# A graph message-passing layer on one core: the prologue with two PSUM banks per counting engine and node blocks loaded in it, and message windows of 112 rows in place of 128

## The chip, the cores and the metric

The kernel runs on one core of a Trainium2 chip. The metric is the device time of one launch in microseconds (us), lower is better.

## What is computed

There are 100,000 nodes with 128 float32 features and 50,000 edges, sorted by their destination `dst`. For each edge the features of node `src` and 9 edge attributes go through five small tensor products (weights 32x32) into a message of 128 values; the messages are summed over `dst`, added to the node's own row, and each row is layer-normalised.

```
summand = _tensor_product(x[i], edge_attr, [w0, w1, w2, w3, w4])
out = jax.ops.segment_sum(summand, j, num_segments=x.shape[0])
return out / float(np.sqrt(NUM_NEIGHBORS))
...
x = _layernorm(x + _L0_gnn_ref(x, edge_index, edge_attr_9, ...), axis=-1)
```

## The kernel before, in words

**Slots.** One loop, unrolled, of slots `q`. Slot `q` works on edge tile `q` (512 edges, 98 tiles) and on node block `o = q - LAG = q - 7` (1024 nodes, 98 blocks). Each engine has a function for its share of a slot (`pool_slot`, `pe_slot`, `act_slot`, `dve_slot`, `sp_slot`) and runs the slots in order; semaphores tie the engines together. Nothing reorders the instructions: the order of each engine's queue is that of the code.

**An edge tile.** GpSimd (POOL) gathers the 512 rows of `x` by index into `xg` (four indirect DMAs, line 500), `XB - 1` = 7 tiles ahead of the slot. TensorE (PE) transposes them into `xt_ps`, ScalarE (ACT) copies them to `xts`. PE makes the coefficients `c_ps` (line 541) from the split edge attributes `ht`, in three portions; VectorE (DVE) multiplies `xts` by them in three instructions of line 687, the `product` calls for term 2, terms 0 and 1, terms 3 and 4. PE multiplies with the weights (`mt_ps`, lines 588 and 591) and transposes back; ACT copies to `mrow` and stores the tile to `msg_scratch` in HBM (line 798). `ht` comes from `harm_scratch` by a DMA for two tiles (line 295, `harmonics_in`), on SyncE's (SP's) queue.

**A node block.** Its edges lie in one contiguous stretch of `msg_scratch`. For each of 8 boundaries between 64-node halves, SP issues one DMA (line 825) of the `2 * WE` = 128 rows around the boundary's edge position into `win` (4 buffers, `WINS`). The positions are registers loaded from `lo_row` (line 814, every second slot). The block's windows are issued in slot `o + 4`, when the stores of tiles `q - 3` and `q - 4` have landed and the buffer's last reader on PE is done. POOL subtracts the block's first node (`dloc`, line 514) once the windows have landed, DVE compares with an iota into `mask` (line 729), PE multiplies `mask` with `win` into `agg_ps` (line 557). The node's own rows `xn` are loaded two blocks ahead on ACT's queue (line 768). DVE adds half of a block (`ha_y`, line 697), takes statistics (`st`, line 615), ACT normalises (line 655) and stores `out` (line 792).

**The prologue.** The positions come from a count: `dst` lies in 125 rows of 400; for each of 8 odd and 9 even boundaries PE picks by a one-hot matmul the row of `dst` in which the boundary falls (`rows_pe`, line 383), and DVE (odd, line 393) or ACT (even, line 403) counts the entries below it. All odd rows go through one PSUM bank and all even rows through another. Then DVE computes the positions (`lo_f` and on, `windows_dve`), SP stores and reloads them as `lo_row`, and a flag tells whether every side holds at most `WE` edges. With the flag at zero the fast path runs from slot 4 on, else a general one. In the given `dst`, the fullest side holds 50 edges.

Of the kernel before, what the change touches and what calls it, by code (L numbers as in the profile page):

```python
# [7 lines left out]
ALU = mybir.AluOpType  # L8
# [3 lines left out]
P = 128  # L12
# [12 lines left out]
CT = P // CN  # L25
WE = 64
NR = P if RT > 1 else WE
NP = OT * P // WN // 2
NO = 98
LAG = 7  # L30
WINS = 4
XB = 8
PE_TILES = 4
STORED = 1
ROW = P + 1
TERMS = 5
# [36 lines left out]
def build(nc, x, nodes_in, srcT, src_tail, dst, dstT, dst_tail, attrT, wall, cst, gsel, out, FORCE=0):  # L73

    ctx = ExitStack()
    with ctx:
# [44 lines left out]
        cut = sb("cut", [P, NB])  # L121
        less = sb("less", [P, DC])
        sign = sb("sign", [P, DC])
        inrow = sb("inrow", [P, NB])
# [240 lines left out]

        def row_ps(odd):

            return agg_ps[0:NO, 0:OT // 2, :] if odd else agg_ps[0:NO, OT // 2:OT, :]

        def rows_pe(pe, pairs):  # L370


            for i in pairs:
                for odd in (True, False):
                    if odd and i == NP:
                        continue
                    if odd:
                        need(pe, s_cv, i)
                    else:
                        need(pe, s_ca, i)  # L380
                    pe.wait_ge(s_sel, 1)
                    pe.wait_ge(s_iota, 1)
                    nc.tensor.matmul(row_ps(odd).rearrange("p j f -> p (j f)")[:, 0:DC + 1],
                                     sel[0:DK, i if odd else NP + i, :], dhf[0:DK, :], start=True,
                                     stop=True).then_inc(s_gr, 1)

        def count_dve(dve, pairs):
            v = nc.vector
            dve.wait_ge(s_iota, 2)
            for i in pairs:  # L390
                dve.wait_ge(s_gr, 2 * i + 1)
                rows = row_ps(True).rearrange("p j f -> p (j f)")
                v.tensor_scalar(less[0:NO, :], rows[:, 0:DC], cut[0:NO, i:i + 1], 0.0, ALU.is_lt, ALU.add,
                                accum_out=inrow[0:NO, i:i + 1])
                v.tensor_copy(full[0:NO, i:i + 1], rows[:, DC:DC + 1]).then_inc(s_cv, 1)

        def count_act(act, pairs):

            act.wait_ge(s_iota, 2)
            for i in pairs:  # L400
                act.wait_ge(s_gr, 2 * i + 2 if i < NP else 2 * NP + 1)
                rows, c = row_ps(False).rearrange("p j f -> p (j f)"), NP + i
                nc.scalar.activation(sign[0:NO, :], rows[:, 0:DC], ACT.Sign, bias=cut[0:NO, c:c + 1], scale=-1.0,
                                     accum_out=inrow[0:NO, c:c + 1])
                nc.scalar.copy(full[0:NO, c:c + 1], rows[:, DC:DC + 1]).then_inc(s_ca, 1)

        def prologue_dve(dve):
# [3 lines left out]
            v.memset(src_tab[:, E_FULL * QT:NQ * QT], 0)  # L411
            v.memset(dst_tab[:, E_FULL * QT:NQ * QT], NO_NODE).then_inc(s_tz, 1)
            v.memset(gsel_sb[:, :], 0.0)
            v.memset(ht[:, :], 0.0).then_inc(s_hz, 1)
            v.memset(win[:, 0, 0, :], -1.0).then_inc(s_pad, 1)
            v.memset(eps_sb[:, :], EPS)
# [88 lines left out]
        def pool_slot(pool, q0, s, at, nodes):  # L505
            q = q0 + s
            o = q - LAG
            if nodes and 0 <= o + 1 < NO:

                hn, w, first = (o + 1) % 2, (o + 1) % WINS, (o + 1) * OT  # L510
                need(pool, s_mask, o)
                pool.wait_ge(s_iota, 4)
                pool.wait_ge(s_win[w], 16 * NP * ((o + 1) // WINS + 1))
                nc.gpsimd.tensor_tensor(dloc[0:NR, hn, :], win[0:NR, w, :, P], node_base[0:NR, first:first + OT],  # L514
                                        ALU.subtract).then_inc(s_dl, 1)
            if q + XB - 1 < NQ:
                pool_gather(pool, q + XB - 1)

# [56 lines left out]
        def pe_slot(pe, q0, s, at, nodes):  # L575
# [92 lines left out]
        def dve_slot(dve, q0, s, at, nodes):  # L668
# [34 lines left out]
            if norm:  # L703
                ln_shift(dve, o % 2, o - 2)
            if edge:
                product(0, 2)
# [28 lines left out]
        def act_transposed(act, q0, s):  # L735
# [3 lines left out]
            nc.scalar.copy(xts[:, side(s), :], xt_ps[:, :]).then_inc(s_xtc, 1)  # L739

        def act_slot(act, q0, s, at, nodes):
            q = q0 + s
# [9 lines left out]
            if nodes and exists(at, s - LAG - 1, NO) and PE_TILES:  # L752
# [7 lines left out]
                last.then_inc(s_y, 1)  # L760
            if nodes and exists(at, s - LAG + 2, NO):

                xo = (o + 2) % WINS
                if PE_TILES:
                    need(act, s_agg, 2 * o - 2)
                if PE_TILES < OT:
                    need(act, s_yv, o - 1)
                act.dma_start(xn[:, xo * OT:(xo + 1) * OT, :].rearrange("p j d -> p (j d)"),
                              nodes_in[(o + 2) * P:(o + 3) * P, :]).then_inc(s_xn[xo], 16)
            if norm:  # L770
# [36 lines left out]
        def sp_slot(sp, q0, s, at, nodes):  # L807
# [3 lines left out]
            if nodes and exists(at, s - LAG + 3, NO):  # L811
                w = (o + 3) % WINS
                if (o + 3) % 2 == 0:
                    _, los[:] = nc.values_load_multi_w_load_instructions(  # L814
                        lo_row[0:1, (o + 3) * NP:(o + 5) * NP], engines=[mybir.EngineType.SP], min_val=0,
                        max_val=N_EDGES, skip_runtime_bounds_check_because="a sum of a histogram of N_EDGES edges")
                first = (o + 3) % 2 * NP

# [10 lines left out]
            if exists(at, s + 3, NQ) and s % 2:  # L829
                harmonics_in(sp, q + 3)  # L830
# [92 lines left out]
        def general_dve(dve):  # L923
            v = nc.vector
            v.memset(rows_y, 0.0).then_inc(s_gy, 1)
            dve.wait_ge(s_gtri, 2)
# [21 lines left out]
            def normalise(o):  # L948
# [5 lines left out]
                ln_shift(dve, 0, o)  # L954
            dve.wait_ge(s_xn[0], 32 * RT)
            normalise(0)
            with dve.Fori(1, NO) as o:
                dve.wait_ge(s_xn[0], o * (32 * RT) + 32 * RT)
                normalise(o)
# [36 lines left out]
        def _(pool):  # L996
            prologue_pool(pool)
            pool_gather(pool, 0)
            tables_pool(pool)
            for q in range(1, XB - 1):  # L1000
                pool_gather(pool, q)
# [8 lines left out]
        def _(act):  # L1010
            prologue_dma_act(act)
            high_act(act, 0)
            middle_act(act, 0)
            count_act(act, range(0, NP - 1))
            act_transposed(act, 0, 0)
            count_act(act, range(NP - 1, NP + 1))
            straight(act, act_slot, False, 0, SHARED)
# [7 lines left out]
        def _(dve):  # L1025
            prologue_dve(dve)
            count_dve(dve, range(0, NP))
            sorted_dve(dve)
            windows_dve(dve)
# [171 lines left out]
```

## Time and profile before

| | |
|---|---|
| median of 3 runs | 732.7 us (728.82 to 733.45) |
| the profiled execution | 730.76 us |
| its span, first to last instruction | 729.0 us |
| busy: PE, DVE, ACT, POOL | 614.8, 638.5, 568.3, 429.5 us |
| DMA traffic | 216.81 MB, 297 GB/s over the span |

The span is what the trace covers; 1.76 us of the execution lie outside it. The median of the runs is 1.9 us above the profiled execution. Idle time of an engine costs only where others wait for it. A row of a timeline gives the start and the length in us, the engine and the line, the operation with its output and inputs, and their number; the brackets hold the engine's idle time just before and what ended it.

### The profile page before, as it was taken

What the parts mean: (1) busy time and instruction counts of PE and PEld (TensorE: products, weight loads), DVE (VectorE), ACT (ScalarE), POOL (GpSimd) and SP (SyncE); (2) the same over time, 40 slices, a digit from 0 to 9 for tenths busy, and PEclk for the clock granted to TensorE, in tenths of its full rate; (3) what the DMA queues carried; (4) which work ended last, traced back from release to release, by engine and by line L of the source; (5) the groups of instructions that cost most, each with busy time, mean ns of one, the idle gap of its engine ahead of it and who ended that gap; (6) DMA issues with size and microseconds to landing.
All of it is one profiled execution on the core that took longest, in us unless ns stands there. A gap on an engine that the chain in (4) does not pass through costs nothing.

```text
span 729.0 us, 20787 instructions
## 1 busy us (share of the span) xinstructions
PE 614.8 (84%) x5922; PEld 283.3 (39%) x6016; DVE 638.5 (88%) x1925; ACT 568.3 (78%) x1411; POOL 429.5 (59%) x502
## 2 busy tenths in 40 slices
PE   2877699999998898899889898889889998899662
PEld 0223344444444443344344444444334443444331
DVE  4586599999999999899999999899989998999663
ACT  1444188888888888788888888888888887888766
POOL 7777876565676666666666666576656765500000
PEclk9999799999999999999999999999999999999855
DMA  6248899999999999999999999999999999999983
GB/s 197 74 118 250 271 260 327 327 336 327 324 329 330 317 322 322 310 332 330 313 337 341 321 337 321 340 309 333 328 315 329 347 318 318 327 312 288 290 251 119
DMA packets 175153, 216.81 MB, mean 297 GB/s; under 512 B 25039, under 2 KB 129396, under 8 KB 175031
## 3 DMA queue, kind: packets, MB, share of 16 engines
q10 hardware_dynamic: 42785, 129.03, 49.1%
q1 hardware_dynamic: 119702, 60.65, 31.6%
q0 software_dynamic: 12544, 25.72, 12.5%
q8 instruction: 50, 0.82, 0.5%
q14 instruction: 72, 0.59, 0.2%
HBM read 134.82 MB, written 80.41 MB: 295 GB/s over the span
## 4 chain that ended last, share of the span: by engine, by line
DVE 26%; SPq 23%; issue 19%; DMA 15%; POOL 7%; PE 6%; ACT 2%; ACTq 0%; POOLq 0%; another core or an unknown queue 0%; DVEq 0%
SPq L825 20%; DVE prod L687 10%; DMA win<-msg_scratch 8%; DVE st L615 8%; POOL xg L500 7%; DMA msg_scratch<-mrow 5%; SPq L814 3%; DVE ha_y L697 2%; PE c_ps L541 2%; ACT search_on L655 1%; PE mt_ps L588 1%; DVE rstd L640 1%; PE mt_ps L591 1%; DVE nmr L645 1%; DVE both L623 1%
## 5 line engine op out<-in xcount | busy, mean ns | idle before, releaser
L500 POOL DMA_INDIRECT xg<-x,src_tab x392 | 405.5, 1034 | 130.8 <-issue 127.3
L655 ACT ACTIVATE search_on<-ha_y,nmr,rstd 128x128 f32<-128x128 f32 x784 | 322.2, 482 | 59.8 <-DVE nmr L645 58.5
L687 DVE TENSOR_TENSOR prod<-xts,c_ps 128x1024 f32<-128x1024 f32 (+1 forms) x294 | 299.4, 1024 | 3.5 <-PE c_ps L541 3.0
L541 PE MATMUL c_ps<-ht,gsel_sb 128*128 128x512 bf16 x396 | 120.2, 385 | 66.9 <-DVE prod L687 63.6
L615 DVE BATCH_NORM_STATS2 st<-ha_y 128x6 f32<-128x128 f32 x784 | 160.7, 279 | 0.0
L557 PEld LDWEIGHTS agg_ps<-win,mask 64*64 64x64 f32 x3136 | 89.5, 138 | 79.5 <-issue 79.5
L572 PE MATMUL agg_ps<-xn,cst_sb 128*128 128x512 f32 x196 | 107.2, 630 | 12.8 <-ACT ha_y L759 12.8
L557 PE MATMUL agg_ps<-win,mask 64*64 64x128 f32 x3136 | 114.2, 285 | 0.0
L514 POOL TENSOR_TENSOR dloc<-win,node_base 128x8 f32<-128x8 f32 x98 | 20.6, 210 | 148.6 <-DMA win<-msg_scratch 146.1
L588 PE MATMUL mt_ps<-prod,w_sb 128*32 128x512 f32 x784 | 105.3, 609 | 2.4 <-DVE prod L687 2.4
L729 DVE TENSOR_TENSOR mask<-iota_f,dloc 128x512 f32<-128x512 f32 x98 | 67.4, 688 | 42.6 <-POOL dloc L514 22.1
L591 PE MATMUL mt_ps<-prod,w_sb 128*32 128x512 f32 x588 | 101.9, 595 | 0.0
L541 PEld LDWEIGHTS c_ps<-ht,gsel_sb 128*128 128x128 bf16 x490 | 32.6, 97 | 167.2 <-DVE prod L687 158.7
L697 DVE TENSOR_TENSOR ha_y<-xn,agg_ps 128x512 f32<-128x512 f32 x98 | 66.8, 681 | 4.0 <-PE agg_ps L557 4.0
L526 PE MATMUL xt_ps<-cst_sb,xg 128*128 128x128 f32 x392 | 64.0, 286 | 4.3 <-ACT mrow L782 4.3
L739 ACT COPY xts<-xt_ps 128x512 f32<-128x512 f32 x98 | 55.4, 565 | 8.5 <-PE xt_ps L526 8.5
L602 PE MATMUL xt_ps<-cst_sb,mts 128*128 128x128 f32 x392 | 59.4, 274 | 0.0
L787 ACT COPY mts<-mt_ps 128x512 f32<-128x512 f32 x98 | 57.4, 586 | 0.7 <-PE mt_ps L591 0.7
L602 PEld LDWEIGHTS xt_ps<-cst_sb,mts 128*128 128x128 f32 x392 | 49.2, 142 | 19.9 <-issue 1.5
L759 ACT COPY ha_y<-agg_ps 128x512 f32<-128x512 f32 x98 | 55.6, 567 | 1.5 <-PE agg_ps L557 1.5
L782 ACT COPY mrow<-xt_ps 128x512 f32<-128x512 f32 x98 | 56.7, 578 | 0.0
L651 ACT ACTIVATE std<-tot,eps_sb 128x8 f32<-128x8 f32 x98 | 29.4, 301 | 31.1 <-DVE tot L635 28.5
(70 smaller groups left out, 310.0 us busy)
## 6 DMA issues: line engine op xcount, KB each, us to landing
win<-msg_scratch SPq DMA_DIRECT2D x784, 64.5 KB
xn<-nodes_in ACTq DMA_DIRECT2D x98, 512.0 KB
out<-search_on ACTq DMA_DIRECT2D x98, 512.0 KB
msg_scratch<-mrow ACTq DMA_DIRECT2D x98, 258.0 KB
xg<-x,src_tab POOLq DMA_INDIRECT x392
ht<-harm_scratch SPq DMA_DIRECT2D x48, 60.0 KB
harm_scratch<-hp SPq DMA_DIRECT2D x6, 250.0 KB
harm_scratch<-hp SPq DMA_DIRECT2D x6, 200.0 KB
```

What stands on the lines that cost most here:

```text
L500: pool.indirect_dma_start(out=xg[:, b, t, :], out_offset=None, in_=x[:, :], in_offset=bass.IndirectOffsetOnAxis(ap=src_tab[:, c:c + 1], ax ...
L541: last = nc.tensor.matmul(pair[:, i, :], gsel_sb[:, c * P:(c + 1) * P], ht[:, s % WINS * QE:(s % WINS + 1) * QE], start=True, stop=True)
L557: last = nc.tensor.matmul(agg_ps[c * CN:(c + 1) * CN, j, :], mask[b * WN:b * WN + NR // RT, ho, i, :], win[b * WN:b * WN + NR // RT, w, i, ...
L572: nc.tensor.matmul(agg_ps[:, j:end, :], ident, xn[:, xo + j:xo + end, :], start=True, stop=True, skip_group_check=True)
L588: nc.tensor.matmul(mt_ps[c * MUL:(c + 1) * MUL, :], wc, prod[:, 1 - h, c, :], start=True, stop=(c == 0), tile_position=(0, c * MUL))
L591: last = nc.tensor.matmul(mt_ps[c * MUL:(c + 1) * MUL, :], w_sb[:, (1 + c) * MUL:(2 + c) * MUL], prod[:, 1 - h, 4, :], start=False, stop=T ...
L602: last = nc.tensor.transpose(m_ps[:, t * P:(t + 1) * P], mts[:, t * P:(t + 1) * P], perm)
L615: last = nc.vector.bn_stats(st[:, sl, j, :], yt[:, j, :])
L655: last = nc.scalar.activation(ot[:, j, :], yt[:, j, :], ACT.Identity, bias=nmr[:, sl, j:j + 1], scale=rstd[:, sl, j:j + 1])
L687: v.tensor_tensor(prod[:, h, c:c + n, :], xts[:, h, :].unsqueeze(1).to_broadcast([P, n, QE]), pair[:, 0:n, :], ALU.mult).then_inc(s_prod, 1)
L697: v.tensor_tensor(y[:, y1, PE_TILES:OT, :], xn[:, y1 * OT + PE_TILES:(y1 + 1) * OT, :], agg_ps[:, PE_TILES:OT, :], ALU.add).then_inc(s_yv, 1)
L825: sp.dma_start(win[:, w, i, :], rows).then_inc(s_win[w], 16)
```

## The change

- `WE` is 56. Each window is 112 rows, written to partitions 8 to 119 of `win`; the other rows of `win` keep the -1 that a memset of all four buffers writes once. The number of DMAs stays (784).
- In the count, odd rows alternate between the two banks of `agg_ps` and even rows between the two of `c_ps[1]`, so PE waits for the count before the last one instead of the last one. `less` and `sign` have two buffers. The first coefficients into `c_ps[1]` wait for ACT's last count.
- Ten matmuls on zeros (`warm_pe`) run on PE ahead of the count.
- DVE's check that `dst` is sorted comes ahead of its counts.
- The first four blocks of `xn` are loaded in the prologue from ACT's queue, ahead of ACT's counts. Later blocks are loaded three ahead in place of two, later in ACT's slot.
- POOL gathers 3 tiles ahead (`AHEAD`) in place of 7.
- SP loads the positions of four blocks at once (`OFFS`) in place of two. From slot 10 on the `ht` loads go from ACT's queue.
- In DVE's slot the product of terms 0 and 1 comes behind the statistics.

```
-WE = 64
+WE = 56
+EDGE = (P - 2 * WE) // 2
+AHEAD = 3
+OFFS = 4
+HT_ACT = 10
+WARM = 10
...
+        def row_ps(odd, i):
+            if odd:
+                bank = agg_ps[0:NO, (i % 2) * (OT // 2):(i % 2 + 1) * (OT // 2), :]
+                return bank.rearrange("p j f -> p (j f)")
+            return c_ps[1][0:NO, i % 2, :]
+        def warm_pe(pe):
+            pe.wait_ge(s_warm, 1)
+            zeros = mask[:, 0, :, :].rearrange("p j f -> p (j f)")
+            for _ in range(WARM):
+                nc.tensor.matmul(mt_ps[:, :], zeros[:, 0:P], zeros, start=True, stop=True)
...
-                        need(pe, s_cv, i)
+                        need(pe, s_cv, i - 1)
-                        need(pe, s_ca, i)
+                        need(pe, s_ca, i - 1)
...
+            v.memset(mask[:, 0, :, :], 0.0).then_inc(s_warm, 1)
-            v.memset(win[:, 0, 0, :], -1.0).then_inc(s_pad, 1)
+            v.memset(win[:, :, :, :], -1.0).then_inc(s_pad, 1)
...
-            if q + XB - 1 < NQ:
-                pool_gather(pool, q + XB - 1)
+            if q + AHEAD < NQ:
+                pool_gather(pool, q + AHEAD)
...
+                pe.wait_ge(s_ca, NP + 1)
...
+            if edge:
+                product(0, 2)
...
+            if nodes and exists(at, s - LAG + 3, NO) and o >= 1:
+                if PE_TILES:
+                    act.wait_ge(s_agg, 2 * o)
+                if PE_TILES < OT:
+                    act.wait_ge(s_yv, o)
+                nodes_act(act, o + 3)
...
+            if exists(at, s + 3, NQ) and s % 2 and q >= HT_ACT:
+                harmonics_in(act, q + 3)
...
-                if (o + 3) % 2 == 0:
+                if (o + 3) % OFFS == 0:
...
-                        sp.dma_start(win[:, w, i, :], rows).then_inc(s_win[w], 16)
+                        sp.dma_start(win[EDGE:P - EDGE, w, i, :], rows).then_inc(s_win[w], 16)
...
+            for n in range(WINS):
+                nodes_act(act, n)
```

Three places in the engines' queues show what moves. On POOL, around the branch to the fast path (`flag`), up to the first `dloc`; before:

```order
L339 IOTA node_base 128x784
L500 DMA xg<-x,src_tab 128x128 x40
L971 TENSOR_LOAD flag
L971 ISA x2
L972 COMPARE_AND_BRANCH
L500 DMA xg<-x,src_tab 128x128 x8
L514 TENSOR_TENSOR dloc<-win,node_base 128x8
```

and with the change:

```order
L345 IOTA node_base 128x784
L518 DMA xg<-x,src_tab 128x128 x24
L997 TENSOR_LOAD flag
L997 ISA x2
L998 COMPARE_AND_BRANCH
L518 DMA xg<-x,src_tab 128x128 x8
L532 TENSOR_TENSOR dloc<-win,node_base 128x8
```

With the four gathers ahead of these rows, 52 gather DMAs stood before the first `dloc`, and now 36.

On ACT, from the split of the first attribute piece to the first counts (`sign`); before:

```order
L346 ACTIVATE hp<-ha_y,cst_sb 100x512
L351 CAST hp<-ha_y 100x512
L403 ACTIVATE sign,inrow<-agg_ps,cut 98x400
L405 COPY full<-agg_ps 98x1
```

and with the change:

```order
L352 ACTIVATE hp<-ha_y,cst_sb 100x512
L357 CAST hp<-ha_y 100x512
L763 DMA xn<-nodes_in 128x1024 x4
L420 ACTIVATE sign,inrow<-c_ps,cut 98x400
L422 COPY full<-c_ps 98x1
```

Four loads of 512 KB stand ahead of the counts, and the counted rows come from `c_ps`.

On DVE, one steady slot from `ha_y` to `mask`; before:

```order
L697 TENSOR_TENSOR ha_y<-xn,agg_ps 128x512
L640 RECIPROCAL rstd<-std 128x8
L687 TENSOR_TENSOR prod<-xts,c_ps 128x512
L645 SCALAR_TENSOR_TENSOR nmr<-both,rstd 128x8
L687 TENSOR_TENSOR prod<-xts,c_ps 128x1024
L615 BN_STATS st<-ha_y 128x6 x8
L623 TENSOR_TENSOR both<-st 128x16
L624 TENSOR_TENSOR dif<-st 128x8
```

and with the change:

```order
L716 TENSOR_TENSOR ha_y<-xn,agg_ps 128x512
L659 RECIPROCAL rstd<-std 128x8
L706 TENSOR_TENSOR prod<-xts,c_ps 128x512
L664 SCALAR_TENSOR_TENSOR nmr<-both,rstd 128x8
L634 BN_STATS st<-ha_y 128x6 x8
L706 TENSOR_TENSOR prod<-xts,c_ps 128x1024
L642 TENSOR_TENSOR both<-st 128x16
L643 TENSOR_TENSOR dif<-st 128x8
```

The same instructions in number and shape; one product and the statistics have changed places.

## Rows read from the trace of the kernel before

**Rows 1.** The page: busy time by engine; shares of the chain that ended last.

```profile
PE 614.8 (84%) x5922; PEld 283.3 (39%) x6016; DVE 638.5 (88%) x1925; ACT 568.3 (78%) x1411; POOL 429.5 (59%) x502
...
DVE 26%; SPq 23%; issue 19%; DMA 15%; POOL 7%; PE 6%; ACT 2%; ACTq 0%; POOLq 0%; another core or an unknown queue 0%; DVEq 0%
```

**Rows 2.** Busy time in stretches: PE, PEld, DVE, ACT, POOL; clock, DMA share, GB/s.

```profile
20.00:40.00 20.00, 15.88 (x56) 5.27 (x58) 11.60 (x37) 8.29 (x28) 15.43 (x16) 0.93 0.24 59
60.00:80.00 20.00, 10.16 (x68) 3.80 (x68) 10.10 (x12) 4.88 (x10) 15.86 (x16) 0.87 0.94 280
500.00:600.00 100.00, 91.05 (x914) 42.16 (x923) 95.15 (x292) 85.58 (x215) 65.30 (x78) 1.00 1.02 327
```

**Rows 3.** DMA, 100 to 650 us: packets in all; SP's queue, with its share.

```profile
DMA packets 145208, 178.99 MB, mean 325 GB/s; under 512 B 20465, under 2 KB 107720, under 8 KB 145112
...
q1 hardware_dynamic: 98477, 46.35, 32.0%
```

**Rows 4.** DVE: `ha_y` of slots 8 to 98; its waits then; two steady slots.

```profile
L697 DVE TENSOR_TENSOR ha_y<-xn,agg_ps x91: 673/681/687, 85.4 to 675.7; 128x512 f32<-128x512 f32 x91
...
DVE mask L729 <- issue: 20.6, 22, 2.1
...
309.60 0.69 DVE L697 TENSOR_TENSOR ha_y<-xn,agg_ps 128x512 f32<-128x512 f32 x1
...
315.88 0.68 DVE L697 TENSOR_TENSOR ha_y<-xn,agg_ps 128x512 f32<-128x512 f32 x1
```

**Rows 5.** SP's queue: window issues at start, middle, end; the position loads.

```profile
57.50 9.65 SPq L825 DMA_DIRECT2D win<-msg_scratch  x16
...
317.45 10.91 SPq L825 DMA_DIRECT2D win<-msg_scratch  x16
...
675.14 31.30 SPq L825 DMA_DIRECT2D win<-msg_scratch  x42
...
L814 SPq TENSOR_LOAD <-lo_row x49: 976/1228/3647, 55.0 to 693.5; - x49
```

**Rows 6.** The prologue: memset, wait for `dst`, count on PE and DVE, positions.

```profile
1.98 0.91 DVE L414 MEMSET ht<- 128x1024 uint32 x1 [0.16 <-issue]
...
8.62 0.88 DVE L421 CAST dhf<-dh 126x400 f32<-126x400 int32 x1 [5.56 <-DMA dh<-dst]
...
14.04 14.37 PE L383 MATMUL agg_ps<-dhf,search_on 126*98 126x401 f32 x28 [14.04 <-DVE search_on L429]
...
25.83 0.64 DVE L393 TENSOR_SCALAR_CACHE_REDUCE less<-agg_ps,cut 98x400 f32<-98x400 f32 x1 [1.01 <-PE agg_ps L383]
...
27.56 0.63 DVE L393 TENSOR_SCALAR_CACHE_REDUCE less<-agg_ps,cut 98x400 f32<-98x400 f32 x1 [1.01 <-PE agg_ps L383]
...
28.68 1.51 PE L383 MATMUL agg_ps<-dhf,search_on 126*98 126x401 f32 x4
...
32.86 0.17 DVE L453 TENSOR_TENSOR lo_f<-inrow,full 98x8 f32<-98x8 f32 x1 [1.14 <-ACT full L405]
```

**Rows 7.** Slots 6 and 7: `dloc` on POOL, `mask` on DVE.

```profile
78.51 0.21 POOL L514 TENSOR_TENSOR dloc<-win,node_base 128x8 f32<-128x8 f32 x1
...
78.75 0.69 DVE L729 TENSOR_TENSOR mask<-iota_f,dloc 128x512 f32<-128x512 f32 x1 [9.63 <-POOL dloc L514]
...
84.51 0.69 DVE L729 TENSOR_TENSOR mask<-iota_f,dloc 128x512 f32<-128x512 f32 x1 [2.12 <-POOL dloc L514]
```

**Rows 8.** PE: the same matmul pair in slots 7 and 8.

```profile
81.78 1.91 PE L572 MATMUL agg_ps<-xn,cst_sb 128*128 128x512 f32 x2
...
89.24 1.02 PE L572 MATMUL agg_ps<-xn,cst_sb 128*128 128x512 f32 x2
```

**Rows 9.** Chain: a window's landing. POOL: a last gather. PE: transposes two slots on.

```profile
457.58 7.95 DMA win<-msg_scratch
...
312.43 1.00 POOL L500 DMA_INDIRECT xg<-x,src_tab  x1 [0.30 <-issue]
...
320.52 0.66 PE L526 MATMUL xt_ps<-cst_sb,xg 128*128 128x128 f32 x4
```

More of the change, by code:

```diff
@@ L121, in build @@
         cut = sb("cut", [P, NB])
-        less = sb("less", [P, DC])
-        sign = sb("sign", [P, DC])
+        less = sb("less", [P, 2, DC])
+        sign = sb("sign", [P, 2, DC])
         inrow = sb("inrow", [P, NB])
@@ L167, in build @@
         s_dz = sem("s_dz")
+        s_warm = sem("s_warm")
         s_tz = sem("s_tz")
@@ L364, in low_dve @@
                                     ALU.subtract).then_inc(s_hl, 1)
-        def row_ps(odd):
-            return agg_ps[0:NO, 0:OT // 2, :] if odd else agg_ps[0:NO, OT // 2:OT, :]
+        def row_ps(odd, i):
[8 more added lines that the diff above has]
+                nc.tensor.matmul(mt_ps[:, :], zeros[:, 0:P], zeros, start=True, stop=True)
         def rows_pe(pe, pairs):
@@ L377, in rows_pe @@
                     if odd:
-                        need(pe, s_cv, i)
+                        need(pe, s_cv, i - 1)
                     else:
-                        need(pe, s_ca, i)
+                        need(pe, s_ca, i - 1)
                     pe.wait_ge(s_sel, 1)
                     pe.wait_ge(s_iota, 1)
-                    nc.tensor.matmul(row_ps(odd).rearrange("p j f -> p (j f)")[:, 0:DC + 1],
+                    nc.tensor.matmul(row_ps(odd, i)[:, 0:DC + 1],
                                      sel[0:DK, i if odd else NP + i, :], dhf[0:DK, :], start=True,
@@ L391, in count_dve @@
                 dve.wait_ge(s_gr, 2 * i + 1)
-                rows = row_ps(True).rearrange("p j f -> p (j f)")
-                v.tensor_scalar(less[0:NO, :], rows[:, 0:DC], cut[0:NO, i:i + 1], 0.0, ALU.is_lt, ALU.add,
+                rows = row_ps(True, i)
+                v.tensor_scalar(less[0:NO, i % 2, :], rows[:, 0:DC], cut[0:NO, i:i + 1], 0.0, ALU.is_lt, ALU.add,
                                 accum_out=inrow[0:NO, i:i + 1])
@@ L401, in count_act @@
                 act.wait_ge(s_gr, 2 * i + 2 if i < NP else 2 * NP + 1)
-                rows, c = row_ps(False).rearrange("p j f -> p (j f)"), NP + i
-                nc.scalar.activation(sign[0:NO, :], rows[:, 0:DC], ACT.Sign, bias=cut[0:NO, c:c + 1], scale=-1.0,
+                rows, c = row_ps(False, i), NP + i
+                nc.scalar.activation(sign[0:NO, i % 2, :], rows[:, 0:DC], ACT.Sign, bias=cut[0:NO, c:c + 1], scale=-1.0,
                                      accum_out=inrow[0:NO, c:c + 1])
@@ L704, in dve_slot @@
                 ln_shift(dve, o % 2, o - 2)
-            if edge:
-                product(0, 2)
             if stats:
@@ L739, in act_transposed, with nodes_act @@
             nc.scalar.copy(xts[:, side(s), :], xt_ps[:, :]).then_inc(s_xtc, 1)
+        def nodes_act(act, n):
+            xo = n % WINS
+            act.dma_start(xn[:, xo * OT:(xo + 1) * OT, :].rearrange("p j d -> p (j d)"),
+                          nodes_in[n * P:(n + 1) * P, :]).then_inc(s_xn[xo], 16)
         def act_slot(act, q0, s, at, nodes):
@@ L760, in act_slot @@
                 last.then_inc(s_y, 1)
[L761 to L769, printed above, removed]
             if norm:
@@ L812, in sp_slot @@
                 w = (o + 3) % WINS
-                if (o + 3) % 2 == 0:
+                if (o + 3) % OFFS == 0:
                     _, los[:] = nc.values_load_multi_w_load_instructions(
-                        lo_row[0:1, (o + 3) * NP:(o + 5) * NP], engines=[mybir.EngineType.SP], min_val=0,
+                        lo_row[0:1, (o + 3) * NP:min(o + 3 + OFFS, NO) * NP], engines=[mybir.EngineType.SP], min_val=0,
                         max_val=N_EDGES, skip_runtime_bounds_check_because="a sum of a histogram of N_EDGES edges")
-                first = (o + 3) % 2 * NP
+                first = (o + 3) % OFFS * NP
                 for t in (q - 3, q - 4):
@@ L828, in sp_slot @@
                                      rows.rearrange("(t p) d -> p t d", p=WE)).then_inc(s_win[w], 16)
-            if exists(at, s + 3, NQ) and s % 2:
+            if exists(at, s + 3, NQ) and s % 2 and q < HT_ACT:
                 harmonics_in(sp, q + 3)
@@ L924, in general_dve @@
             v = nc.vector
+            dve.wait_ge(s_xn[0], 16)
             v.memset(rows_y, 0.0).then_inc(s_gy, 1)
@@ L954, in normalise @@
                 ln_shift(dve, 0, o)
-            dve.wait_ge(s_xn[0], 32 * RT)
+            dve.wait_ge(s_xn[0], 16 + 32 * RT)
             normalise(0)
             with dve.Fori(1, NO) as o:
-                dve.wait_ge(s_xn[0], o * (32 * RT) + 32 * RT)
+                dve.wait_ge(s_xn[0], o * (32 * RT) + 32 * RT + 16)
                 normalise(o)
@@ L999, in _ @@
             tables_pool(pool)
-            for q in range(1, XB - 1):
+            for q in range(1, AHEAD):
                 pool_gather(pool, q)
@@ L1013, in _ @@
             middle_act(act, 0)
-            count_act(act, range(0, NP - 1))
+            for n in range(WINS):
+                nodes_act(act, n)
+            count_act(act, range(0, NP))
             act_transposed(act, 0, 0)
-            count_act(act, range(NP - 1, NP + 1))
+            count_act(act, (NP,))
             straight(act, act_slot, False, 0, SHARED)
@@ L1026, in _ @@
             prologue_dve(dve)
+            sorted_dve(dve)
             count_dve(dve, range(0, NP))
-            sorted_dve(dve)
             windows_dve(dve)
@@ L1040, in _ @@
         def _(pe):
-            rows_pe(pe, range(0, NP - 1))
+            warm_pe(pe)
+            rows_pe(pe, range(0, NP))
             pe.wait_ge(s_cst, 16)
             pe_transpose(pe, 0, 0)
-            rows_pe(pe, range(NP - 1, NP + 1))
+            rows_pe(pe, (NP,))
             pe.wait_ge(s_wsc, 1)
```

## Prediction

> **What bounds the kernel now.** I read the busy shares first: no engine is full over the span, DVE is nearest with 88%, and the chain that ended last goes from DVE (26%) to SP's queue (23%), to the DMAs (15%) and back [rows 1]. So the middle is looked at by stretches: there the DMA engines are busy for 1.02 of the time and DVE for 0.95, PE for 0.91 [rows 2]. DVE's floor is the distance of two `ha_y` in slots without a wait: 315.88 - 309.60 = 6.28 us. From slot 8 to slot 98 (85.4 to 675.7 us) 90 slots take 590.3 us, 6.56 each; at the floor it would be 565. Of the 25 us between, DVE's wait ahead of `mask` holds 20.6 in 22 places [rows 4], and `mask` waits for `dloc`, which waits for windows. The steady part is thus a DMA rate of 6.5 us a slot, a little above a DVE rate of 6.28.
>
> SP's queue shows the same from the other side. 16 windows, those of two slots, are issued in 9.65 us at the start, 0.60 us each, but in 10.91 us in the middle, 0.68 each; and when slot 98 begins, 42 windows are still to come, where the four blocks 94 to 97 would be 32. They take 31.30 us, 0.745 each [rows 5]: a queue that is held up by the transfers ahead of it and sets the tail.
>
> The start has two bounds. The count stage goes in single file, matmul, count, matmul, through one bank per engine: a pair takes 27.56 - 25.83 = 1.73 us and DVE idles 1.01 of it [rows 6]. Then in slot 6 DVE idles 9.63 us and in slot 7 another 2.12 for `dloc` [rows 7]. There POOL is the late one: no idle stands before the first `dloc`, which comes straight behind the 52 gather DMAs queued ahead of it.
>
> **The change part by part.**
>
> *Count stage.* The first matmul starts at 14.04 us and the positions begin at 32.86: 18.8 us. With two banks PE sets the pace. Two counts' matmuls, back to back, last 1.51 us, so one costs at most 0.75; the single-file pair bounds it from above at 0.86 [rows 6]. 16 x 0.75 + the first's 0.9 + the four transposes between (0.66, [rows 9]) + ACT's last count, 0.8 with its copy if like DVE's 0.64 = 14.4 us, a gain of 4.4. The pair of 1.51 holds a start-up latency, so 0.65 each is possible (gain 6.1), and the first pairs before ran on a slow clock: the same matmul pair that takes 1.02 us takes 1.91 after an idle gap [rows 8]. I take 5.2, between 3 and 6.5. `warm_pe` costs nothing if it ends by 14 us: it begins near 2.1 us, behind a memset that stands just ahead of the one at 1.98; two or three matmuls at 1.9 and the others at 0.9 end at 13 to 14; if all ten were slow, at 21, which would take 7 us back. Its memset and that of `win` are DVE work: 1024 elements took 0.91 us, so 512 + 4128 elements are some 4.1 us, in front of a wait of 5.56 us for `dst` [rows 6]. Nothing, then; without that cover 4.1 us. DVE's sorted check (two passes over 400 columns, 0.64 each like a count, and a short one) moves ahead of the counts, where the second bank hides it from PE. The four `xn` issues on ACT end before the first count is ready; their 2 MB go into a stretch in which the DMAs are 0.24 busy [rows 2].
>
> *POOL.* 16 fewer gather DMAs of 1.30 us (1.00 + 0.30 idle) [rows 9] ahead of the first `dloc` move it from 78.5 to some 58 us; POOL no longer decides. The idle 9.63 + 2.12 = 11.75 us go [rows 7]. What is late next is PE, whose slot cannot be much shorter than 5.7 us (0.91 of 6.28, [rows 2, 4]), and the windows: 16 of them are issued from 57.50 us [rows 5], 5 us sooner with the count, and land within 4 to 8 us. I give back 2 us for these: 9.7, between 5 and 12. First `ha_y` at 85.4 - 5.2 - 9.7 = 70.5 us.
>
> *Windows of 112 rows.* SP's queue has 98477 packets and 32.0% of the engines' time in 550 us. If all of it were windows, the share of each of the 550 / 6.56 = 84 slots is 0.320 x 550 / 84 = 2.10 us, an eighth of which is 0.26 us. By bytes it is less: a window is 128 x 129 x 4 = 66,048 bytes, an eighth of eight of them is 66 KB of 178.99 MB / 84 = 2.13 MB, 3.1% of 6.56 us, 0.20 [rows 3]. I take 0.24, as packets this small cost by number; bounds 0.20 and 0.26. It lies on the path, since the DMAs are the bound: 6.56 falls to 6.32. It cannot go below DVE's 6.28, whose work is unchanged. 90 x 0.24 = 21.3 with rounding; between 18 and 25. The four blocks loaded early and the four fewer gathers ahead of slot 8 nearly cancel in the DMA sum.
>
> *The engine rule behind this.* One window's 112 rows divide over 16 engines as 7 each where 128 gave 8. By the Trainium skill (DMA: Bandwidth & Descriptors, the section on why a DMA increments its semaphore by 16) the number of engines is the largest up to 16 that divides the slowest dimension, which is 16 for 112 too. No row of before shows 112 rows; had the rule given fewer engines, the eighth would not come.
>
> *SP's queue.* Half of the 49 position loads go (1.23 us each at the median), 42 of 48 `ht` issues (those of odd slots from 11 on) leave it [rows 5]. SP then needs 8 x 0.60 + 0.5 = 5.3 us of a slot's 6.3, and the backlog shrinks. On ACT the `ht` issue and the later `xn` load with its new waits stand ahead of the last five normalisations and of `xts`. Both waits are for work early in the same slot; I price them at nothing, with ACT 0.86 busy [rows 2] as the cover, and at 0 to 0.1 us a slot otherwise.
>
> *Order on DVE.* The statistics begin 1.1 us sooner and need ACT's copy of the other half; the product later gives PE more time. Nothing on the floor, -3 to +3 us in all.
>
> *Tail.* 53.3 us from 675.7 to 729.0. With some 36 windows left at 0.745 x 7/8 = 0.65 us in place of 42 at 0.745, issuing takes 23.5 us in place of 31.3, a gain of 7.8; the normalising and storing behind limit it, so 5.3, between 2 and 9.
>
> *Sum.* 5.2 + 9.7 + 21.3 + 5.3 = 41.5 us; 729.0 - 41.5 = 687.5 of span, with 1.76 outside it 689.3. The profiled execution lies 1.9 us under the median of the runs, which allows a little: 690 us.
>
> **Rivals.**
>
> *The windows' time does not fall.* A window ends with its slowest share. If that share is set by the SBUF side, where partitions 8 to 119 leave most groups of partitions with all their rows, the transfer of 112 rows lasts as long as that of 128. Steady part and tail stay: 729.0 - 5.2 - 9.7 - 1.5 + 1.8 = 714 us, the 1.5 for the one 512 KB block fewer that the tail loads, at 325 GB/s [rows 3]. Against it stands that the engines are busy by packets of all queues together [rows 2, 3], of which one in eight of SP's goes. By the Trainium skill (SBUF — State Buffer, Door 1) there are 16 ports of 8 partitions each; of those 112 partitions 12 ports still get 8 rows and 4 get 4, so the fullest port has as much as before. Chance 12%.
>
> *Something takes POOL's place in slots 6 to 8.* Windows 0 and 1, or the copies behind them, come as late as `dloc` did; the 9.7 fall to some 2: 698 us. For it: the DMAs were 0.94 busy from 60 to 80 us [rows 2]. Against: the early `xn` loads and four gathers leave that stretch. Chance 15%.
>
> *DVE gapless.* The steady part at the floor (a further 4 us) and the tail at its bound (4 more): 681 us. Chance 8%.
>
> *The short gather lead stops PE.* The last gather of a slot starts at 312.43 us and ends at 313.43; with a lead of 3 its rows are wanted by transposes like those at 320.52, 7.1 us later. A window of eight DMAs took up to 7.95 us to land [rows 9]. If gathers land in less than 7.1 us, nothing happens; if they need 7.7 in the full DMA queues, each slot waits 0.6 and takes 6.9 us: 70.5 + 621 + 48 + 1.8 = 741 us, slower than before. Against: one gather DMA carries a quarter of a tile, and slower slots would empty the queues again. Chance 4%.
>
> **How the numbers follow.** 61% is left for 690 us (its own range 684 to 697). The range 681 to 712 takes in the gapless case and the one at 698, and leaves out 714 and 741, 16%. A measurement of this kernel tells about 1% (7 us) from no change. Faster by over 1%: all cases but the last and a part of mishaps not named, 95%; within 1%: 2%; slower: 3%.
>
> **What would show it.** After: first `ha_y` near 70.5 us; positions near 27.7; PE's counts without the 1.01 us idle; no `dloc` wait of 9.6 in slot 6; slots of 6.3 us; fewer than 38 windows left at slot 98; SP's packets down by about 12,500. If slots stay at 6.5 the window step is wrong; if PE's transposes wait for gathers, the lead is too short. The whole is wrong if PE's warming runs past 14 us or ACT becomes late with `xts`.

## The result: slower by 6.8%, and the profile after

| | before | after | forecast |
|---|---|---|---|
| median of the runs, us | 730.8 (728.82 to 733.45) | 781.1 (776.31 to 784.12) | 690 |
| profiled execution: time, span | 730.8, 729.0 | 776.3, 774.6 | 689.3, 687.5 |
| first `ha_y` (slot 8) | 85.4 | 70.1 | 70.5 |
| us per slot, slots 8 to 98 | 6.559 | 7.261 | 6.32 |
| rest behind slot 98 | 53.3 | 51.0 | 48 |

The kernel before has a fourth run here beside the three that gave 732.7. The ratio of the times is 1.068, with a 95% interval in brackets here and below: [1.0608, 1.0753]. All medians and ratios are of runs in the faster of two states; three of the ten runs of one kernel, e2 below, were in the slower one, at 724.2 to 729.7 us. The start came out as forecast. Nearly all of the miss is in the middle: 0.94 us a slot above the forecast, 85 us over 90 slots; the tail adds 3.

The page of after: busy time by engine, and the chain that ended last; they answer to [rows 1].

```profile
PE 626.7 (81%) x5942; PEld 290.9 (38%) x6036; DVE 642.5 (83%) x1926; ACT 562.4 (73%) x1411; POOL 432.0 (56%) x502
...
ACT 25%; DVE 21%; issue 17%; PE 14%; SPq 9%; DMA 6%; ACTq 5%; another core or an unknown queue 2%; POOL 0%; DVEq 0%; POOLq 0%
```

No engine got much more work: DVE is busy for 642.5 us where it was 638.5, and PE, which now has the warming, for 626.7 where it was 614.8. The span grew by 46 us, so most of this is waiting. ACT was 2% of the chain and is 25%. SP's queue and the DMAs, 38% before, are 15%.

Stretches of after; columns as in [rows 2].

```profile
500.00:600.00 100.00, 80.91 (x809) 37.68 (x816) 83.49 (x255) 74.48 (x190) 58.66 (x69) 0.98 0.94 280
```

DVE falls from 0.95 to 0.83 busy and the DMA engines from 1.02 to 0.94: neither is as full as before. The start and the SP queue next, rows that answer to [rows 6, 7] and [rows 4]:

```profile
2.08 11.63 PE L385 MATMUL mt_ps<-mask 128*128 128x512 f32 x20 [2.08 <-DVE mask L430]
...
27.43 0.17 DVE L471 TENSOR_TENSOR lo_f<-inrow,full 98x8 f32<-98x8 f32 x1 [1.97 <-ACT full L422]
...
63.89 0.69 DVE L748 TENSOR_TENSOR mask<-iota_f,dloc 128x512 f32<-128x512 f32 x1
...
L716 DVE TENSOR_TENSOR ha_y<-xn,agg_ps x91: 672/677/691, 70.1 to 723.6; 128x512 f32<-128x512 f32 x91
```

The warming ends at 13.71 us, ahead of the first count's matmul at 14.15; the positions stand at 27.43 us where 27.7 was forecast; the `mask` that idled 9.63 us has no idle. No run leaves the warming out, so its share in this is not shown.

DVE's, ACT's and SP's waits of after, 100 to 650 us (us in total, times, longest):

```profile
DVE rstd L659 <- ACT std L670: 78.4, 46, 3.2
DVE mask L748 <- issue: 2.1, 5, 0.8
...
ACT search_on L674 <- PE c_ps L559: 38.3, 15, 3.1
ACT search_on L674 <- remote: 24.5, 14, 2.2
ACT search_on L674 <- issue: 22.9, 40, 3.3
...
SPq L850 <- DMA msg_scratch<-mrow: 80.4, 50, 4.2
```

DVE's 20 us ahead of `mask`, the mark of late windows, are gone, and in their place it waits 78.4 us in 46 places for ACT's `std`. ACT itself is held 38.3 + 24.5 + 22.9 us ahead of `search_on`, the normalisations. One slot's second half on ACT shows by what (start, duration, engine; the bracket is idle time before it):

```profile
307.34 0.35 ACTq L763 DMA_DIRECT2D xn<-nodes_in  x1
307.73 0.78 ACTq L815 DMA_DIRECT2D out<-search_on  x1
307.77 0.59 ACT L803 COPY mts<-mt_ps 128x512 f32<-128x512 f32 x1
308.55 0.46 ACTq L821 DMA_DIRECT2D msg_scratch<-mrow  x1
309.11 1.59 ACTq L301 DMA_DIRECT2D ht<-harm_scratch  x1
310.74 2.03 ACT L674 ACTIVATE search_on<-ha_y,nmr,rstd 128x128 f32<-128x128 f32 x5 [2.38 <-PE c_ps L559]
313.15 0.30 ACT L670 ACTIVATE std<-tot,eps_sb 128x8 f32<-128x8 f32 x1
...
313.48 0.20 DVE L659 RECIPROCAL rstd<-std 128x8 f32<-128x8 f32 x1 [2.26 <-ACT std L670]
```

Four DMAs are issued in a row. The copy of `mts` ends at 308.36, and ACT then does nothing for 2.38 us: the fourth issue, `ht`, lasts from 309.11 to 310.70, and the normalisations begin 0.04 us later. The profile names PE `c_ps` as releaser, but the end of the issue fits. Then come `xts` and `std`, and `std` is 2.26 us late for DVE. So here the compute that stands behind the issues in ACT's queue waits until the last of them is over. How long an issue takes (min/median/max ns) in before and then in after, 100 to 650 us:

```profile
L768 ACTq DMA_DIRECT2D xn<-nodes_in x84: 346/346/381, 100.1 to 643.9; - x84
L792 ACTq DMA_DIRECT2D out<-search_on x84: 338/339/374, 102.9 to 646.6; - x84
L798 ACTq DMA_DIRECT2D msg_scratch<-mrow x84: 338/339/664, 103.5 to 647.2; - x84
```

```profile
L763 ACTq DMA_DIRECT2D xn<-nodes_in x76: 345/352/397, 102.0 to 647.9; - x76
L815 ACTq DMA_DIRECT2D out<-search_on x76: 439/445/1991, 102.4 to 648.3; - x76
L821 ACTq DMA_DIRECT2D msg_scratch<-mrow x76: 344/447/1975, 102.9 to 648.8; - x76
L301 ACTq DMA_DIRECT2D ht<-harm_scratch x38: 451/1156/1954, 110.0 to 649.3; - x38
```

The issue of `xn`, the first of the row, is as short as before (352 ns at the median for 346), where each had compute around it. Those that come straight behind another are longer: 0.45 us for `out` and the store, 1.16 for `ht` (0.8 more than a lone one) and up to 1.95.

### The profile page after: what moved, and what is told of

The parts are those of the page before. It is cut to its first block, busy times and chain, and to the rows that moved or that the text cites. A ratio compares the mean times of both kernels' runs of the same rounds, so it can differ in the third digit from the quotient of the medians.

```text
span 774.6 us, 20804 instructions
## 1 busy us (share of the span) xinstructions
PE 626.7 (81%) x5942; PEld 290.9 (38%) x6036; DVE 642.5 (83%) x1926; ACT 562.4 (73%) x1411; POOL 432.0 (56%) x502
## 4 chain that ended last, share of the span: by engine, by line
ACT 25%; DVE 21%; issue 17%; PE 14%; SPq 9%; DMA 6%; ACTq 5%; another core or an unknown queue 2%; POOL 0%; DVEq 0%; POOLq 0%
ACT search_on L674 16%; DVE prod L706 8%; SPq L850 7%; DVE st L634 7%; PE c_ps L559 4%; ACT xts L758 3%; DMA win<-msg_scratch 3%; DMA msg_scratch<-mrow 3%; ACT mrow L798 2%; PE agg_ps L575 2%; SPq L839 2%; ACTq L301 2%; PE agg_ps L590 2%; DVE ha_y L716 2%
## 5 line engine op out<-in xcount | busy, mean ns | idle before, releaser
L532 POOL TENSOR_TENSOR dloc<-win,node_base 128x8 f32<-128x8 f32 x98 | 25.1, 256 | 184.6 <-DMA win<-msg_scratch 165.6
L575 PEld LDWEIGHTS agg_ps<-win,mask 64*64 64x64 f32 x3136 | 92.1, 141 | 80.2 <-issue 80.2
L575 PE MATMUL agg_ps<-win,mask 64*64 64x128 f32 x3136 | 117.1, 290 | 0.0
L659 DVE RECIPROCAL rstd<-std 128x8 f32<-128x8 f32 x98 | 19.8, 202 | 93.0 <-ACT std L670 92.6
```

The lines of the kernel that those rows point to most:

```text
L575: last = nc.tensor.matmul(agg_ps[c * CN:(c + 1) * CN, j, :], mask[b * WN:b * WN + NR // RT, ho, i, :], win[b * WN:b * WN + NR // RT, w, i, ...
```

## Experiments

The change has two pieces on ACT's queue: `xn`'s load is issued later in the slot (behind the `mts` copy, directly ahead of `out`, and a block further ahead), and the `ht` load comes to ACT behind the message store. Slot times below are, as in the table, the distance of the 1st and the 91st `ha_y` over 90, in the one profiled execution of each kernel, which can lie a few us off the median. The kernel before was run beside each group.

**Each piece by itself.** Run 1, `ht` back on SP; run 2, `xn` back at its old place, directly behind the copy of `ha_y`; run 3, both; run 4, only the narrower windows put into the kernel before.

```
e1:  -HT_ACT = 10
     +HT_ACT = 1000
e2:  (behind ACT's copy of ha_y)
     +if nodes and exists(at, s - LAG + 2, NO) and o >= 2:
     +    act.wait_ge(s_agg, 2 * o - 2)
     +    act.wait_ge(s_yv, o - 1)
     +    nodes_act(act, o + 2)
     (ahead of the out issue)
     -if nodes and exists(at, s - LAG + 3, NO) and o >= 1:
     -    act.wait_ge(s_agg, 2 * o)
     -    act.wait_ge(s_yv, o)
     -    nodes_act(act, o + 3)
e3:  e1 and e2
e4, to before:  -WE = 64
     +WE = 56
     -    sp.dma_start(win[:, w, i, :], rows)
     +    sp.dma_start(win[EDGE:P - EDGE, w, i, :], rows)
```

> The change with the 42 ht loads back on SP's queue, all else as changed. Theory A (the ht issue holds ACT: in the changed kernel ACT idles some 70 us between the ht issue and its last five normalisations, and DVE's rstd waits 87 us for ACT's std behind it): DVE's waits for std fall from 87 us to under 15, slots from about 7.1 us to 6.3 to 6.5, time 705 to 720 us. Theory B (the later xn load puts 1 MB ahead of the message store on ACT's queue, and SP waits 86 us for stores): SP still waits over 60 us for stores and the time stays above 750 us. Theory C (a window of 112 rows from partition 8 is no cheaper, or dearer): SP's issues of windows stay at 0.87 us each and slots at about 7.

> The change with the later xn loads at their old place in ACT's slot and two blocks ahead; the first four stay in the prologue; ht stays on ACT's queue. Theory A: the ht issue still holds ACT in every second slot, DVE's waits for std stay above 60 us, time 755 to 780 us. Theory B: the stores land sooner, SP's wait for them falls from 86 us to under 20, time 705 to 730 us. Theory C: as the changed kernel, 770 to 785 us.

> The change with both: ht on SP's queue and xn at its old place, two ahead. Theories A and B together: 690 to 705 us, what the prediction forecast of the change, with slots of 6.3 us. Theory C: slots stay above 6.5 us and the time is 712 to 720 us, which is the start's 15 us alone.

> The kernel before with windows of 112 rows alone (and the memset of all of win). If the eighth of the packets comes off a DMA bound: slots from 6.56 to 6.3 us, time 705 to 712 us. Theory C: 728 to 740 us, or above if the rows from partition 8 cost more.

| | median us | ratio to before, 95% interval | us per slot |
|---|---|---|---|
| after | 781.1 | 1.068 [1.0608, 1.0753] | 7.261 |
| `ht` on SP | 750.5 | 1.0255 [1.0205, 1.0305] | 6.962 |
| `xn` old | 718.5 | 0.98 [0.9761, 0.9839] | 6.701 |
| both | 700.1 | 0.9556 [0.9504, 0.9607] | 6.438 |
| before, 112 rows | 719.0 | 0.9816 [0.9764, 0.9868] | 6.449 |

The two together are 0.82 us a slot (7.261 - 6.438), 74 us over 90 slots. The late `xn` is 0.52 of it (6.962 - 6.438) and `ht` 0.26 (6.701 - 6.438). Theory A, that it is the `ht` issue that holds ACT, missed as the whole cause: with `ht` on SP the time is above its 705 to 720 us, and with `ht` on ACT and the old `xn` below its 755 to 780. Theory C fell too: the 112 rows alone make the kernel before faster. So did theory B, that the late `xn` costs because SP then waits for message stores. The waits of SP in after with `xn` old, and with `ht` on SP:

```profile
SPq L850 <- DMA msg_scratch<-mrow: 70.5, 52, 3.3
```

```profile
SPq L850 <- DMA msg_scratch<-mrow: 2.8, 2, 1.8
```

With 70.5 us of that wait left the time fell by 63 us, and with 2.8 left it fell by 31. What follows the time is another pair. DVE of after with `ht` on SP, and of after with both undone:

```profile
DVE mask L748 <- issue: 41.7, 45, 2.4
DVE rstd L659 <- ACT std L670: 19.5, 23, 2.4
```

```profile
DVE mask L748 <- issue: 21.5, 18, 2.4
DVE rstd L659 <- ACT std L670: 1.9, 5, 0.9
```

Between these two runs, which differ by the late `xn` alone, the waits for `std` grow by 0.22 us a slot and those ahead of `mask`, for late windows, by 0.28 (the totals over 79 and 85 slots). So ACT being late is one of two ways in which the late `xn` alone costs its 0.52, and not the larger one. In after, with both pieces, ACT is nearly all of it: DVE's waits are 1.06 us a slot there, 1.04 of them for `std`, against 0.27 in the run with both undone, 0.02 of them for `std`.

**What about the late `xn` costs: its distance, its place, or its neighbours.** Without `ht` on ACT in each: the third block ahead but at the old place; the late place but two blocks ahead; and behind the store, last of the three.

```
e5:  e3 with o + 3 at the old place (waits for 2 * o and o)
e6:  e1 with o + 2 at the late place (waits for 2 * o - 2 and o - 1)
e7:  e1 with xn's block moved from ahead of out to behind the message store
```

> As e3_both, but xn loaded three blocks ahead, at the old place in ACT's slot (behind the copy of half a block, ahead of the normalisations), with the waits that this needs. If the place ahead of out and the message store is what costs (theory place): as e3_both, 697 to 705 us, slots 6.4 to 6.5 us. If the third block in flight or its waits are what costs (theory distance): 735 us or more, slots towards 6.96 as in e1_ht_sp.

> As e1_ht_sp (ht on SP's queue), but the late xn load is two blocks ahead in place of three, so its waits are met long before. Theory place: 740 to 755 us, slots 6.8 to 7.0, as e1_ht_sp. Theory distance: 697 to 710 us.

> As e1_ht_sp, but the xn load (three ahead) is issued behind the message store in place of ahead of out. If it costs because the store waits behind 1 MB on the same queue: the store now has only out ahead of it, time 700 to 715 us. If it costs because three issues in a row on ACT's queue hold ACT up, or because xn and out overlap: 730 to 750 us, with issue times of 0.45 us and over on the last of the three.

Measured: e5 709.8 us, 0.9681 [0.9603, 0.9759], 6.609 a slot; e6 752.2 us, 1.0291 [1.0212, 1.0371], 6.963; e7 746.6 us, 1.021 [1.0146, 1.0274], 6.980. The distance makes nothing at the late place (6.963 for 6.962). At the old place it costs 0.17 a slot in the profiled execution, the slowest of e5's four (10 us, 0.11 a slot, by the medians), which I had not expected: DVE waits 33.5 us ahead of `mask` there, for 21.5 in e3, so windows come later; why an earlier load should do that is not settled. Behind the store, `xn` is as dear as ahead of `out`, but by another wait. DVE and ACT of e7, and its issue of `xn`, now third in the row:

```profile
DVE rstd L659 <- ACT std L670: 57.1, 75, 1.7
...
ACT search_on L674 <- PE agg_ps L575: 64.2, 72, 1.6
...
L763 ACTq DMA_DIRECT2D xn<-nodes_in x79: 346/635/1849, 102.2 to 646.6; - x79
...
310.94 0.68 ACTq L763 DMA_DIRECT2D xn<-nodes_in  x1
311.66 1.65 ACT L674 ACTIVATE search_on<-ha_y,nmr,rstd 128x128 f32<-128x128 f32 x4 [0.74 <-PE agg_ps L575]
```

The issue that comes last of the row is the long one, whichever DMA it is (the store has 338/344 here, and 338/444 in e1), and compute waits behind it. ACT's 64.2 us are put down to PE `agg_ps`, but the `xn` issue ends at 310.94 + 0.68 = 311.62 us and the normalisations begin at 311.66.

**The late place in the kernel before, alone.**

```
e9, to before:  xn's block, unchanged, moved to directly ahead of the out issue
```

> The kernel before with one edit: the xn load, still two blocks ahead, is issued directly ahead of out and the message store in ACT's slot. Theory place (a third DMA issued right behind two others on ACT's queue holds ACT, and ACT has no slack): the store's issue rises from 0.34 to 0.45 us and more, slots from 6.56 to about 7.1 us, time 770 to 785 us. If it needs something else of the change (windows of 112 rows, gathers 3 ahead): 725 to 740 us.

Measured: 776.6 us, 1.0625 [1.0582, 1.0667], 7.069 a slot for 6.559. One moved issue costs 0.51 a slot and 46 us, nearly the whole loss of the change, with the old prologue and 128-row windows. Its issues and waits:

```profile
L792 ACTq DMA_DIRECT2D out<-search_on x78: 357/446/2035, 102.7 to 649.0; - x78
L798 ACTq DMA_DIRECT2D msg_scratch<-mrow x78: 442/452/2402, 103.2 to 649.5; - x78
...
DVE mask L729 <- issue: 40.3, 49, 2.4
DVE rstd L640 <- ACT std L651: 15.1, 19, 1.8
...
ACT search_on L655 <- issue: 41.1, 78, 2.6
```

ACT idles 41.1 us in 78 places ahead of the normalisations, 0.53 a slot, for 0.7 in 3 places before. ACT's waits of before, 100 to 650 us:

```profile
ACT search_on L655 <- DVE nmr L645: 52.4, 84, 0.9
...
ACT search_on L655 <- issue: 0.7, 3, 0.3
```

DVE's wait for windows doubles to 40 us as well (20.6 in [rows 4]), with 301 GB/s for the 325 of [rows 3]. SP's window issues are 47.6% of the chain from 300 to 650 us, where they were 17.0% before, and each takes longer: the rows of line 825 from 100 to 650 us give a mean of 0.66 us a window in before and of 0.74 in e9, 0.6 more for the eight of a slot. One such row of e9:

```profile
305.45 12.36 SPq L825 DMA_DIRECT2D win<-msg_scratch  x16
```

So beside ACT's stop the windows come late, by SP's queue. That the placement of `xn`'s issue costs the 46 us is shown; how they divide between ACT's stop and the late windows is not, nor why SP's issues lengthen: whether because `xn`, `out` and the store now go out together, or because a slower ACT spreads the traffic otherwise, no run here separates.

**The good places.** `xn` old, and `ht` on ACT but at the slot's start, where the nearest issues are compute away.

```
e8, to e2:  (ahead of xn's block, at the slot's start)
     +if exists(at, s + 2, NQ) and s % 2 == 0 and q > HT_ACT:
     +    harmonics_in(act, q + 2)
     (behind the message store)
     -if exists(at, s + 3, NQ) and s % 2 and q >= HT_ACT:
     -    harmonics_in(act, q + 3)
```

> As e2_xn_old (xn at its old place, ht on ACT's queue), but the ht load is issued at the start of the even slots, ahead of the xn load, and not behind the message store. If the ht issue costs by its own length on ACT: DVE still waits for std, 715 to 725 us as e2_xn_old. If it costs because it stands right behind the store and waits for the queue to take it: the issue falls from 1.2 to 1.6 us to about 0.5, slots 6.45 to 6.55, time 700 to 707 us.

Measured: **690.9 us**, 0.9463 [0.9382, 0.9545], 6.313 a slot: the best of all, 5.4% under before and 11.5% under after, below both of the times expected of it, and at the 690 and 6.32 that were forecast for the change. One half slot on its ACT:

```profile
306.07 0.35 ACTq L817 DMA_DIRECT2D out<-search_on  x1
306.18 0.57 ACT L807 COPY mrow<-xt_ps 128x512 f32<-128x512 f32 x1
306.66 0.58 ACT L812 COPY mts<-mt_ps 128x512 f32<-128x512 f32 x1
306.78 0.34 ACTq L823 DMA_DIRECT2D msg_scratch<-mrow  x1
307.18 2.03 ACT L674 ACTIVATE search_on<-ha_y,nmr,rstd 128x128 f32<-128x128 f32 x5
...
L301 ACTq DMA_DIRECT2D ht<-harm_scratch x42: 350/350/597, 99.8 to 615.4; - x42
```

`out` is issued ahead of two copies and the store under the second; the normalisations start at once, with no idle. In the code `out` stands behind both copies. So the order of the code is not that of the starts, as I had put it ahead of the prediction: the issue of `out` began while these copies, in front of it in the queue, had yet to run. The store can't do that, as it waits for the `mrow` copy: that one ends at 306.75, and the store's issue starts at 306.78. The `ht` issue, which took 1156 ns at the median in after and 841 in e2, takes 350.

**Two in a row.** In e8, the `out` block moved behind the store.

```
e11, to e8:  out's block (with its wait for s_norm) moved to directly behind the message store
```

> As e8_ht_start with the message store issued ahead of out. If the store's landing is on the path (SP waited 34 us for stores in e8_ht_start): SP's wait falls under 15 us, time 684 to 690. If DVE's 6.28 us a slot is the bound by now (slots 6.31): within 2 us of e8_ht_start. If out now stalls ACT: slower.

Measured: 712.1 us, 0.9773 [0.9729, 0.9817], 6.566 a slot, 0.25 more than e8 for a swap of two issues. Its `out` issue and ACT's idle ahead of the normalisations:

```profile
L823 ACTq DMA_DIRECT2D out<-search_on x84: 338/446/1762, 102.3 to 645.6; - x84
...
ACT search_on L674 <- issue: 43.5, 85, 1.8
```

0.51 us in each of 85 slots. The issue behind an issue takes 446 ns for 348, and, more than that, no copy is left to hide it: behind the store, `out` too has to wait for the `mrow` copy. DVE waits 25.5 us for `std` and none for windows, so here ACT's stop is at work alone. The 21 us are about half of the 43.5: at 6.31 ACT had some slack left.

**The two steps of the forecast that remain,** on e8: the short gather lead undone, and the 128-row windows.

```
e10, to e8:  -AHEAD = 3
             +AHEAD = 7
e12, to e8:  -WE = 56
             +WE = 64
```

> As e8_ht_start with gathers 7 tiles ahead, as before. Step of the prediction: 16 more gather DMAs ahead of the first dloc put POOL back in charge of slots 6 and 7; the first mask waits about 12 to 15 us for dloc, first ha_y near 85 us in place of 71.4, time about 10 us above e8_ht_start, 698 to 704 us. If windows would be late there anyway: within 3 us of e8_ht_start.

> As e8_ht_start with windows of 128 rows. The window step as predicted, 0.24 us a slot: 6.31 to 6.5, 708 to 714 us. As e4_we56 measured it on the kernel before, 0.11 us a slot: 700 to 704 us. Nothing: 691 us.

Measured: e10 703.6 us, 0.9663 [0.9617, 0.9709], 6.277 a slot, which is DVE's 6.28 of the forecast; e12 697.0 us, 0.9567 [0.9521, 0.9613], 6.360 a slot. With the old lead both waits for `dloc` are back, where [rows 7] had 9.63 and 2.12:

```profile
78.76 0.69 DVE L748 TENSOR_TENSOR mask<-iota_f,dloc 128x512 f32<-128x512 f32 x1 [12.23 <-POOL dloc L532]
...
84.52 0.69 DVE L748 TENSOR_TENSOR mask<-iota_f,dloc 128x512 f32<-128x512 f32 x1 [2.11 <-POOL dloc L532]
```

The first `ha_y` comes at 85.5 us for 71.4, and the run is 12.7 us longer. The windows' rows, SP's queue: that of before stands in [rows 3]; here are those of e4 (112 rows alone), of e8, and of e12 (e8 with 128 rows).

```profile
q1 hardware_dynamic: 89490, 41.64, 32.8%
```

```profile
q1 hardware_dynamic: 89876, 40.62, 30.5%
```

```profile
q1 hardware_dynamic: 100301, 46.05, 31.8%
```

## Why the prediction was wrong, step by step

- **The issues on ACT: the step that failed.** "On ACT the `ht` issue and the later `xn` load with its new waits … I price them at nothing, with ACT 0.86 busy [rows 2] as the cover, and at 0 to 0.1 us a slot otherwise." They cost 0.82 us a slot, 74 us over 90 slots (after against e3), where nothing was put down and 0.1 a slot was the most. I looked at the waits in front of the issues and not at the issues. A DMA issue on ACT stops what is behind it, as is seen at 309.11 to 310.74 us; at the old places a wait or a copy covered the 0.34 us, at the new ones nothing does, and in a row they grow. In after DVE's waits are 0.79 a slot above those of e3, all of it for ACT's `std`. With the late `xn` alone ACT's lateness is only a part, as far as DVE's waits tell (0.22 for `std`, 0.28 for late windows), and why windows come late behind it stays open. And 0.86 busy was no cover. 0.856 x 6.56 is 5.61 us a slot; ahead of the normalisations ACT also waits for DVE's `nmr`, 52.4 us in 84 slots (the row above, under e9), 0.62 each, by the order of the work. Together that is 6.23 of 6.56, and of the 6.28 that the forecast went toward 0.05 is left. This is an estimate, as the wait can shrink with the slot: in e8 the same sum (482.7 + 50.8 us over 87 slots) is 6.13 of 6.31. That row of waits stands in the trace of before.
- **No rival had this mechanism.** The last of the prediction's signs, "ACT becomes late with `xts`", comes near it: ACT was late, and `std` behind `xts` is where DVE waited. But it had no price and no chance. The slower case that I had, PE without its gathers, did not come about: in after and in e8 none of PE's transposes waits for a gather.
- **Count stage: right.** Positions at 27.43 us for a forecast of 27.7; the counts' matmuls follow each other every 0.67 us, between my 0.65 and 0.75.
- **POOL: right.** First `ha_y` at 70.1 for 70.5 us; the sum of both steps, 15.3 us, was forecast as 14.9. But they do not add as I had them. With the long lead and the quick count (e10) the first `ha_y` is at 85.5 us, as before, and DVE's idle for `dloc` is 12.23 us in place of 9.63: while POOL is late the count stage is worth nothing there, and the lead is worth 14.1 (12.7 in the time) once the count is quick.
- **Windows of 112 rows: oversized.** 0.24 us a slot forecast, bounds 0.20 and 0.26; measured 0.11 alone on before (12 us, e4) and 0.05 on e8 (6 us, e12). The second is not clear of noise, as the intervals of e8 and e12 overlap, and at 6.31 DVE's 6.28 leaves little to gain. (90 x 0.24 is 21.6, not 21.3.) The packets of the windows fell by an eighth as forecast, those of SP's whole queue by 10.5% (119,702 to 107,158 in all, before and e3), but their share of the engines' time did not: 32.0% before, 32.8% in e4. 32.0% x 550 / 98477 against 32.8% x 550 / 89490 makes a packet 13% dearer; on e8 (30.5% for 89,876 packets, 31.8% for 100,301 in e12) it is 7%. This goes toward the rival of the SBUF side and does not prove it. By the Trainium skill (SBUF — State Buffer, Door 1), with 16 ports of 8 partitions each, the fullest port gets as many rows of 112 as of 128. The packets' share agrees with that, the 0.05 to 0.11 that came does not wholly.
- **SP's queue: undersized.** I gave its relief nothing in the slots. e8 has most of the `ht` loads on ACT, without cost there, and e3 has all on SP; that is 0.125 a slot (6.313 for 6.438), 11 us, or 9 by the medians. The two were not run beside each other and their intervals just overlap, so the size is loose. So the forecast's 6.32 was reached by e8, another kernel, with two errors that cancel, which is luck: too much for the windows, nothing for SP.
- **Order on DVE:** e3 and e4 differ by the prologue, the gather lead, this order and the halved position loads, and their slots are 6.438 and 6.449. Together these make nothing in the slots; none was tried alone but the lead (e10).
- **Tail:** 51.0 for 48 us; 49.5 in e8, 47.1 in e3.

## What to carry to other kernels

A DMA issue is an instruction of its engine. Count its time against the compute that waits behind it, and count more for an issue that stands directly behind another. Look also at what an issue waits for, since the issues and the compute behind it wait with it. Put issues where the engine waits anyway or where a copy runs over them, one at a time. And the slack of an engine is the slot less its busy time less the waits that the order forces on it, not one less its busy share.

## What the runs showed of the hardware that I had not expected

- The issue of one and the same DMA on ACT takes 0.34 to 0.35 us with compute around it and a median of 0.44 to 1.16 us as the second to fourth in a row, up to 3.5 (the store in e6). Why it grows no run here shows. The Trainium skill (DMA: Bandwidth & Descriptors, "Issuing engines are not separate DMA queues") says that issuing from several engines saves only the sequencer's time, which is usually small beside the DMA. Here an issue of 0.34 us is small beside the 7.95 us that a window took to land [rows 9], and the issues still decided the time: `ht`'s issue moved within ACT's queue is worth 28 us (e2 to e8, 718.5 to 690.9), the swap of `out` and the store 21.
- With DMAs of 112 rows of 516 bytes in place of 128, SP's queue, with a tenth fewer packets, took as large a share of the engines' time (32.8% for 32.0%), and 4% less in the other pair (30.5% for 31.8%).
- With compute around it, an issue can start ahead of compute that stands in front of it in the code: `out` at 306.07 us in e8, the copies at 306.18 and 306.66.
- A releaser is inferred. ACT's stops behind issues appear as waits for PE `c_ps`, `agg_ps` or "remote"; the end of the issue, 0.04 us ahead of the instruction, tells.
